# Dispatch sums and combine weights computed beside the expert weights' stream, and a reordered second attention layer

## The chip, the cores and the metric

The program runs on one core of one Trainium2 chip. The metric is the device time of one execution in microseconds (us). Engines are named as in the profile: PE (TensorE), DVE (VectorE), ACT (ScalarE), POOL (GpSimd) and SP (SyncE, which here only issues DMAs).

## The reference

Everything is float32. A graph attention network of two layers comes first, then a soft mixture of 64 experts, each with a residual:

```python
x = x + gnn(layernorm(x))            # 1250 nodes, 768 features, 40000 edges + self loops
x = x + ffn(layernorm(x))
# gnn: layer 1 has 8 heads of 96 features, then elu, layer 2 has 1 head of 768
# ffn, with n = 64 experts of p = 16 slots, d = 768, hidden h = 1536:
logits = einsum('md,npd->mnp', x, phi_n)        # 1250 x 1024
D = softmax(logits, axis=nodes)                 # dispatch
C = softmax(logits, axis=slots)                 # combine
Xs = einsum('md,mnp->npd', x, D)                # the slots' inputs
hdn = gelu(layernorm(Xs) * g + b) @ w1 + b1 ... # exact gelu after w1 and b1
Ys = hdn @ w2 + b2
Y = einsum('sd,ms->md', Ys, C)
```

`w1` is 64 x 768 x 1536 and `w2` 64 x 1536 x 768, in float32 some 604 MB together.

## The kernel before, in words

One hand-scheduled program for each engine; semaphores carry every dependence, and each engine works strictly in the order written. Node tiles are 125 rows, 10 of them (`NT`). The 1024 slots are 8 groups (`ST`) of 8 experts (`GE`), so 128 slots each.

The stages, in order of time. (1) Edge counts and the first layer's projection. (2) First layer's attention in 16 blocks (8 heads times 2 halves of the nodes), 10 units each: ACT `upper` and `exponential`, POOL `add`, DVE `weighted`, PE `gather` (L1428). (3) The second layer: `terms2(n)` (L1457) makes the attention terms of half `n` of the nodes, `project(i)` (L1468) the features of tile `i`, `elu` on DVE (L1101) finishes the last blocks of layer 1 (`sums_out`, `below` on ACT feed it), `gather2` (L1505) sums over neighbours. (4) The logits, tile by tile: `flip_x` (L1548) turns the normalised tile, `product` (L1556) multiplies it by `phi`, `turn_l` (L1563) turns the logits so that DVE's `node_max` (L1227) can take maxima over nodes, DVE's `slot_softmax` (L1219 to L1223) and ACT's `combine_exp` make the combine weights, and `turn_c` (L1570) turns these for `CT`. POOL keeps copies of tile and logits (`keep_x`, `keep_l`). (5) The dispatch, group by group, after a matmul that spreads the maxima (L1594): DVE `less` (L1260), ACT `disp` (exp, L851), PE `sums` (L1607, 20 matmuls), DVE `inputs` (L1267 to L1278, a layer norm), PE `flip` (L1615), DVE `gain` (L1283, L1285) into `XGT`. (6) The experts: for each group `up` (L1659, weights `w1`), `turn_h` (L1670), `hidden` (ACT copy L877, DVE bias L1314, ACT gelu L883), `down` (L1679 for the bias, L1686 for `w2`), `results` (L1321), then the combine: `combine_part` (L1647) on PE and `onto` (L1327) on DVE, 20 of each.

The expert weights pass through a ring of 3 slots (`RING`); a use fills one slot with two DMAs of 1.5 MB, there are 12 uses (`USES`) in a phase, and 16 phases (`up` and `down` of 8 groups). SP fetches into a slot when PE has given it back (`w_used`). The order of phases on PE is `up(0)`, `up(1)`, `down(0)`, `up(2)`, `down(1)` and so on, so `hidden` of a group runs while PE works on another group's `down`. The first three fetches wait for stage 5 (`ds_ready`, `xs_psum`), since the ring lies on `XH2`. The small DMA of `fb2` (`fetch_b2`) waits for `ys_ready` and stands ahead of that group's `w2` fetches in SP's queue. A fp32 matmul shows as two records in the trace, so x24 is 12 matmuls.

## Time and profile before

| what | value |
|---|---|
| median of 3 runs | 2585.76 us (2585.12 to 2588.86) |
| profiled execution, its own time | 2586.9 us |
| its span in the trace | 2585.2 us |
| mean granted clock of PE | 0.852 |
| busy share of the span | PE 70%, PEld 31%, DVE 31%, ACT 18%, POOL 15% |
| chain that ended last | DMA 43%, PE 32%, DVE 5%, ACT 4% |
| weights' DMAs | x384 of 1536.0 KB, HBM read 638.80 MB in all |

The profile divides the span into 40 slices of 64.6 us; the chain that ended last is followed back from the last instruction through whatever released each step.

### The profile page before, as it was taken

To read this page: it belongs to the slowest core of one execution; us is meant where nothing else is said; L and a number is where in the kernel's file an instruction comes from. 1 tells how busy PE (TensorE), PEld (TensorE's weight loads), DVE (VectorE), ACT (ScalarE), POOL (GpSimd) and SP (SyncE) were. 2 spreads that over 40 slices of the span, in tenths; PEclk is the share of its full clock that TensorE was granted. 3 is DMA by queue.
4 is the path that set the end of the run, shared out by engine and by line. 5 is a ranking of instruction groups with operands and counts; after the bars stand their busy time and mean duration, and the time that the engine had idled before them with its cause. 6 is when DMAs were issued, how large, how long until landed. Compare 5 with 4: busy or idle time off the path is not lost.

```text
span 2585.2 us, 24507 instructions
## 1 busy us (share of the span) xinstructions
PE 1821.7 (70%) x8949; PEld 793.9 (31%) x8949; DVE 808.5 (31%) x1377; ACT 452.7 (18%) x658; POOL 375.7 (15%) x303
## 2 busy tenths in 40 slices
PE   0798477778999898975566666666656666666666
PEld 0454244345656454531111111211211211112112
DVE  4898899994324222430000100101101001001002
ACT  0001687884321132300000000000000000000000
POOL 4000777774230010000000000000000000000000
PEclk9999788888899998987777977877878878778779
DMA  5001012211040000059999999999999999999988
GB/s 113 1 0 54 26 53 61 63 48 34 30 121 1 0 0 0 0 226 425 425 425 425 425 425 425 425 426 426 425 426 426 425 426 426 426 426 425 426 350 327
DMA packets 133931, 647.40 MB, mean 250 GB/s; under 512 B 19142, under 2 KB 22214, under 8 KB 133873
## 3 DMA queue, kind: packets, MB, share of 16 engines
q1 hardware_dynamic: 133873, 646.65, 61.8%
q8 instruction: 33, 0.54, 0.1%
q14 instruction: 25, 0.20, 0.0%
HBM read 638.80 MB, written 3.98 MB: 249 GB/s over the span
## 4 chain that ended last, share of the span: by engine, by line
DMA 43%; PE 32%; DVE 5%; ACT 4%; issue 3%; SPq 1%; POOL 1%; ACTq 0%; DVEq 0%; PEldq 0%
DMA arena<-in_L_ffn_w_dram 42%; PE ps L1686 6%; PE ps L1659 5%; PE ps L1505 5%; PE ps L1607 4%; PE ps L1556 4%; PE ps L1468 3%; PE ps L1428 2%; SPq L477 1%; ACT ps L697 1%; DVE arena L1092 1%; DMA arena<-row_dram 1%; DVE ps L1051 1%; ACT arena L688 1%; PE ps L1457 1%
## 5 line engine op out<-in xcount | busy, mean ns | idle before, releaser
L1686 PE MATMUL ps<-arena 128*32 128x384 f32 x3072 | 411.2, 699 | 271.0 <-DMA arena<-in_L_ffn_w_dram 271.0
L1659 PE MATMUL ps<-arena 128*32 128x512 f32 x2304 | 358.1, 770 | 238.4 <-DMA arena<-in_L_ffn_w_dram 233.3
L1686 PEld LDWEIGHTS ps<-arena 128*32 128x32 f32 x3072 | 118.9, 145 | 556.6 <-DMA arena<-in_L_ffn_w_dram 351.8
L1428 PE MATMUL ps<-arena 125*97 125x313 f32 x640 | 229.4, 505 | 59.8 <-DVE arena L1092 55.7
L1327 DVE TENSOR_TENSOR arena<-ps,arena 125x384 f32<-125x384 f32 x160 | 89.3, 558 | 503.1 <-PE ps L1647 495.2
L552 POOL TENSOR_TENSOR arena<-arena 125x626 f32<-125x626 f32 x160 | 221.6, 1408 | 48.0 <-ACT arena L688 39.3
L1659 PEld LDWEIGHTS ps<-arena 128*32 128x32 f32 x2304 | 78.5, 132 | 487.1 <-DMA arena<-in_L_ffn_w_dram 307.0
L1321 DVE COPY arena<-ps 128x768 f32<-128x768 f32 x8 | 7.7, 959 | 607.4 <-PE ps L1686 607.4
L618 POOL COPY arena<-arena 128x1250 f32 (+1 forms) x8 | 9.8, 1227 | 1217.8 <-PE ps L1647 1217.8
L1428 PEld LDWEIGHTS ps<-arena 125*97 125x97 f32 x640 | 112.8, 191 | 162.9 <-DVE arena L1092 72.9
L1092 DVE SCALAR_TENSOR_TENSOR arena<-ps,arena 125x626 f32<-125x626 f32 x160 | 128.3, 804 | 28.3 <-ACT ps L697 28.3
L697 ACT ACTIVATE ps<-arena 125x626 f32<-125x626 f32 x160 | 124.5, 778 | 58.7 <-DVE arena L1092 45.5
L1505 PE MATMUL ps<-arena 125*125 125x384 f32 (+1 forms) x400 | 130.4, 486 | 0.8 <-ACT arena L720 0.8
L877 ACT COPY arena<-ps 128x1536 f32<-128x1536 f32 x8 | 11.5, 1439 | 677.6 <-PE ps L1659 677.6
L688 ACT ACTIVATE arena<-arena 125x626 f32<-125x626 f32 x160 | 128.2, 803 | 0.0
L1647 PE MATMUL ps<-arena 128*125 128x384 f32 x320 | 124.2, 514 | 1.1 <-DVE arena L1321 1.1
L883 ACT ACTIVATE arena<-arena 128x768 f32<-128x768 f32 x16 | 12.6, 834 | 630.4 <-PE ps L1686 627.9
L1051 DVE SCALAR_TENSOR_TENSOR ps<-arena,ps 125x626 f32<-125x626 bf16 x128 | 111.2, 868 | 2.2
L1607 PE MATMUL ps<-arena 125*128 125x384 f32 (+1 forms) x320 | 106.8, 494 | 4.1 <-ACT arena L851 4.1
L1556 PE MATMUL ps<-arena 128*125 128x512 f32 x240 | 105.6, 597 | 0.0
L1373 PE MATMUL ps<-arena 125*125 125x500 f16 x320 | 79.4, 397 | 23.7 <-DVE arena L980 23.7
L980 DVE TENSOR_SCALAR arena<-arena 125x500 f16<-125x500 f16 x320 | 86.8, 346 | 18.2 <-PE ps L1373 18.1
(198 smaller groups left out, 1565.0 us busy)
## 6 DMA issues: line engine op xcount, KB each, us to landing
arena<-in_L_ffn_w_dram SPq DMA_DIRECT2D x384, 1536.0 KB, 15.6
arena<-in_x_dram SPq DMA_DIRECT2D x2, 3360.0 KB
arena<-al_dram SPq DMA_DIRECT2D x16, 313.0 KB, 3.8
arena<-row_dram SPq DMA_DIRECT2D x16, 312.5 KB, 3.7
arena<-in_L_gnn_W_dram SPq DMA_DIRECT2D x12, 384.0 KB, 5.8
arena<-row_dram SPq DMA_DIRECT2D x16, 273.4 KB, 4.3
out_dram<-arena SPq DMA_DIRECT2D x5, 672.0 KB
arena<-in_L_ffn_phi_dram SPq DMA_DIRECT2D x1, 3072.0 KB, 28.9
```

Source lines behind the costliest of these rows:

```text
L552: g.tensor_tensor(RL[u % 4], RL[u % 4], R2B[b % 3][0:NP, :], ALU.add).then_inc(summed, 1)
L688: a.activation(RL[u % 4], ADB[b % 2][0:NP, :], ACT.Relu, scale=1 - SLOPE, bias=ALSU[:, k, h:h + 1]).then_inc(upper_ready, 1)
L697: a.activation(XB[u % 2], two(RL[u % 4]), ACT.Exp, bias=ALSL[:, k, h:h + 1]).then_inc(e_ready, 1)
L1051: v.scalar_tensor_tensor(out=MAXB, in0=edges, scalar=al, in1=MAXB, op0=ALU.add, op1=ALU.max).then_inc(max_step, 1)
L1092: v.scalar_tensor_tensor(out=two(PR[u % 3]), in0=XB[u % 2], scalar=1.0, in1=two(CNT3[:, k, base:base + HSP]), op0=ALU.min, op1=ALU.mult).t ...
L1428: last = m.matmul(OUTB[:, f, :], H1[:, k, b % HEADS, :], PR[u % 3][:, HS2 * f:HS2 * f + HS2], start=(k == 0), stop=(k == NT - 1))
L1505: last = m.matmul(ps[0:NP, 4 + 2 * s + f, 0:HALF + f], P2[k][:, NP * i:NP * i + NP], H2[:, k, f * HALF:f * HALF + HALF + f], start=(k == 0 ...
L1556: last = m.matmul(ps[0:NP, 2 + 2 * s + f, :], XCT[s][:, k, :], PHT[:, k, 512 * f:512 * f + 512], start=(k == 0), stop=(k == KD - 1))
L1607: last = m.matmul(ps[:, 2 * p + f, 0:HALF + f], DC[p][:, k, :], XH2[:, k, f * HALF:f * HALF + HALF + f], start=(k == 0), stop=(k == NT - 1))
L1647: m.matmul(ps[0:NP, 5 + n % NPB, 0:HALF], CTC[:, NP * i:NP * i + NP], YS[:, f * HALF:f * HALF + HALF], start=True, stop=True).then_inc(par ...
L1659: last = m.matmul(ps[32 * q:32 * q + 32, j, :], XGS[:, k, q, PSLOT * b:PSLOT * b + 32], RG[slot][:, q, 512 * j:512 * j + 512], start=(u == ...
L1686: last = m.matmul(ps[32 * q:32 * q + 32, 3 + f, 0:HALF], HTS[:, 2 * k + j, q, PSLOT * b:PSLOT * b + 32], RG[slot][:, q, D * j + HALF * f:D ...
```

## The change

**Experts (stages 4 to 6).** Only slot group 0 is dispatched ahead of the stream. `sums(s)` of groups 1 to 7 now stands inside phases 0 to 6, one node tile's two matmuls after each use; `flip`, `gain`, `inputs`, `less` follow in those phases. The combine weights' exp, their turning (`turn_c`, now 10 transposes of one slot group) and the copy to `CTC` stand in phases 7 to 12, 14 and 15 (`TURNED`), with the 20 `part`/`onto` pairs of the group beside the uses. The division by the row sum moves into `onto`, which becomes a `scalar_tensor_tensor` with `RI`. `CT` and `XH2` are gone: the sums take `X2` as it is, with weights scaled by 1/std, and a last column that holds std. Phases run in the plain order `up(g)`, `turn_h(g)`, `down(g)`. The ring no longer overlaps live data: the first three fetches wait only for the end of `gather2`. `fetch_b2` waits for nothing of its own. All loops of stages 4 to 6 are written out (no `Fori`).

**Second layer (stage 3).** The five tiles of `terms2(0)` are placed in the last two blocks of the attention, one after the gathers of units 1, 4 and 7; `terms2(1)` comes after two projections where it was three; `below(15)` on ACT moves ahead of one projection; DVE's running maximum waits for the last gather (`p_used`).

```diff
+DEFER = ST - 1
+TURNED = {DEFER + g: g for g in range(6)}
+TURNED.update({DEFER + 7: 6, DEFER + 8: 7})
...
-        RG = [at(XH2_OFF + RW * (RING - 1 - s), QUAD, HID) for s in range(RING)]
+        RG = [at(RG_OFF + RW * s, QUAD, HID) for s in range(RING)]
...
 # SP
-                    if isinstance(phase, int) and u == 0:
-                        sp.wait_ge(ds_ready, ST)
-                    elif isinstance(phase, int) and u < RING:
-                        sp.wait_ge(xs_psum, ST + 2)
+                if n == 0:
+                    sp.wait_ge(o2_psum, NT)
+                elif n >= RING:
+                    sp.wait_ge(w_used, n - RING + 1)
...
-                sp.wait_ge(ys_ready, g + 1)
-                sp.dma_start(B2G, fb2[bass.ds(g * GE, GE), :]).then_inc(b2g_in, 16)
+            for n in range(2 * ST * USES):
+                fetch(n)
+                if n % (2 * USES) == USES - 1:
+                    g = n // (2 * USES)
+                    sp.dma_start(B2G, fb2[g * GE:g * GE + GE, :]).then_inc(b2g_in, 16)
...
 # ACT
+            spread(0)
+            act.wait_ge(cmb_psum, 1)
+            a.copy(CMB.rearrange("p (a n) -> p a n", n=512), ps[0:NP, 3:5, :]).then_inc(cmb_stored, 1)
+            dispatch(1)
+            for p in range(2 * ST):
+                if p in TURNED:
+                    combine_out(TURNED[p])
+                if parts_of(p):
+                    combine_exp(TURNED[p] + 1)
+                if p < DEFER:
+                    spread(p + 1)
+                if p % 2 == 0:
+                    hidden(p // 2)
+                if p + 1 < DEFER:
+                    dispatch(p + 2)
+                elif p + 1 == DEFER:
+                    combine_exp(0)
...
 # DVE
+            for p in range(2 * ST):
+                if p < DEFER:
+                    weighed(p + 1)
+                if 1 <= p <= DEFER:
+                    gain(p)
+                if p < DEFER:
+                    inputs(p + 1)
+                if p + 1 < DEFER:
+                    less(p + 2)
+                elif p + 1 == DEFER:
+                    combine_less(0)
+                if parts_of(p):
+                    for n in range(2 * NT):
+                        onto(TURNED[p], n)
+                        if n == NT:
+                            combine_less(TURNED[p] + 1)
+                if p % 2 == 0:
+                    hidden(p // 2)
+                else:
+                    results(p // 2)
...
 # PE
+            def beside(p, u):
+                b = 0 if p % 2 else 3
+                if u == 0 and 1 <= p <= DEFER:
+                    flip(p)
+                if p < DEFER and 1 <= u <= NT:
+                    if u == 1:
+                        pe.wait_ge(dsc_ready, p + 1)
+                    sums(p + 1, b, u - 1)
+                if u == 1 and p in TURNED:
+                    turn_c(TURNED[p], b)
+                if u >= 2 and parts_of(p):
+                    part(TURNED[p], 2 * u - 4)
+                    part(TURNED[p], 2 * u - 3)
...
-            with pe.Fori(0, 2) as t:
-                up(t, t)
-                turn_h(t)
-            with pe.Fori(0, 1) as t:
-                down(t, t + 2)
-            with pe.Fori(0, ST - 2) as t:
-                up(t + 2, t * 2 + 3, t)
-                pe.wait_ge(part_added, t * (2 * NT) + (2 * NT + NPB))
-                turn_h(t + 2)
-                down(t + 1, t * 2 + 4)
+            for g in range(ST):
+                up(g)
+                turn_h(g)
+                down(g)
+            for n in range(2 * NT):
+                part(ST - 1, n)
...
 # PE, second layer, inside the attention's loop over blocks b and units k
+                    if b >= NBLK - 2 and k in (1, 4, 7):
+                        i = 3 * (b - NBLK + 2) + k // 3
...
+                        if i < HT:
+                            terms2((i,))
```

On PE, the end of the attention before (L1428 the gathers, L1457 `terms2`, L1418 and L1434 turn sums and rows, L1468 `project`):

```order
L1418 MATMUL ps<-arena 125x1 x5
L1428 MATMUL ps<-arena 97x313 x4
L1434 MATMUL ps<-arena 10x125
L1428 MATMUL ps<-arena 97x313 x6
L1457 MATMUL ps<-arena 125x2 x30
L1418 MATMUL ps<-arena 125x1 x5
L1434 MATMUL ps<-arena 10x125
L1468 MATMUL ps<-arena 125x384 x36
L1457 MATMUL ps<-arena 125x2 x30
```

and in the changed kernel, the last block and what follows (L1380 gathers, L1395 `terms2`, L1370 and L1386 the turns, L1431 `project`):

```order
L1395 MATMUL ps<-arena 125x2 x6
L1380 MATMUL ps<-arena 97x313 x6
L1370 MATMUL ps<-arena 125x1 x5
L1395 MATMUL ps<-arena 125x2 x6
L1380 MATMUL ps<-arena 97x313 x4
L1386 MATMUL ps<-arena 10x125
L1380 MATMUL ps<-arena 97x313 x6
L1370 MATMUL ps<-arena 125x1 x5
L1386 MATMUL ps<-arena 10x125
L1431 MATMUL ps<-arena 125x384 x24
L1395 MATMUL ps<-arena 125x2 x30
```

The first 30 matmuls of `terms2` went from behind the last gather to between the gathers, and the second 30 stand behind 24 instead of 36 of `project`.

On PE, from the last logits to the first expert phase before (L1563 and L1570 the turns, L1594 the maxima, L1607 `sums`, L1615 `flip`, L1659 `up`; a loop of three rounds lies between the branch rows):

```order
L1563 MATMUL ps<-arena 128x125 x8
L1570 MATMUL ps<-arena 128x125 x8
L1594 MATMUL ps<-arena 125x512 x2
L1607 MATMUL ps<-arena 128x384 x10
L1607 MATMUL ps<-arena 128x385 x10
L1628 UNCONDITIONAL_BRANCH
...
L1628 COMPARE_AND_BRANCH
L1607 MATMUL ps<-arena 128x384 x10
L1607 MATMUL ps<-arena 128x385 x10
L1615 MATMUL ps<-arena 128x128 x12
L1693 UNCONDITIONAL_BRANCH
```

and in the changed kernel, after the first group's sums (L1545 `sums`, L1554 the maxima, L1560 `flip`, L1622 `up`):

```order
L1545 MATMUL ps<-arena 128x384
L1545 MATMUL ps<-arena 128x385
L1554 MATMUL ps<-arena 125x512 x2
L1560 MATMUL ps<-arena 128x128 x6
L1622 MATMUL ps<-arena 32x512 x24
L1545 MATMUL ps<-arena 128x384
L1545 MATMUL ps<-arena 128x385
L1622 MATMUL ps<-arena 32x512 x12
L1545 MATMUL ps<-arena 128x384
L1545 MATMUL ps<-arena 128x385
```

Seven of the eight groups' `sums` and `flip` moved from ahead of `up` to between its uses.

On ACT, one pair of phases before (L877 the copy of the hidden sums, L883 gelu):

```order
L877 COPY arena<-ps 128x1536
L878 REGISTER_ALU
L881 REGISTER_ALU
L883 ACTIVATE arena<-arena 128x48x16 x2
```

and in the changed kernel, phases 0 to 6 (L780 sqrt of `spread`, L801 the copy, L805 gelu, L784 exp of `dispatch`):

```order
L780 ACT_TABLE_LOAD
L780 ACTIVATE arena<-arena 128x1
L801 COPY arena<-ps 128x1536
L805 ACT_TABLE_LOAD
L805 ACTIVATE arena<-arena 128x48x16 x2
L784 ACT_TABLE_LOAD
L784 ACTIVATE arena<-arena 125x1280
```

ACT now changes its function table several times in a pair of phases, and the dispatch exp stands behind the gelu.

## Rows read from the trace of the kernel before

**Rows 1.** The page: DMA share in 40 slices (tenths), and DMA issues by line.

```profile
DMA  5001012211040000059999999999999999999988
arena<-in_L_ffn_w_dram SPq DMA_DIRECT2D x384, 1536.0 KB, 15.6
```

**Rows 2.** Windows: busy us (instructions) of each engine, clock, DMA share, GB/s.

```profile
1310.00:1399.00 89.00, 53.99 (x400) 16.75 (x396) 1.76 (x1) 1.44 (x1) 0.96 (x2) 0.75 1.02 425
1399.00:1488.00 89.00, 58.23 (x344) 16.81 (x340) 12.11 (x21) 1.57 (x2) 1.23 (x1) 0.89 1.02 425
```

**Rows 3.** PE's groups, 584 to 617.2 us: xcount | busy, mean ns | idle before.

```profile
L1428 PE MATMUL ps<-arena 125*97 125x313 f32 x70 | 24.4, 485 | 7.3 <-DVE arena L1092 6.2 <-ACT arena L704 1.0
```

**Rows 4.** Timeline of PE behind the last gather: start us, us, operation, [idle before].

```profile
617.00 10.30 PE L1457 MATMUL ps<-arena 128*125 128x2 f32 x60
```

**Rows 5.** Timeline of PE, one tile of the logits.

```profile
887.04 10.46 PE L1556 MATMUL ps<-arena 128*125 128x512 f32 x24
897.34 1.02 PE L1570 MATMUL ps<-arena 125*128 125x125 f32 x8
898.20 0.80 PE L1548 MATMUL ps<-arena 125*128 125x125 f32 x6
899.64 1.04 PE L1563 MATMUL ps<-arena 125*128 125x125 f32 x8 [0.63 <-ACT arena L828]
900.52 10.46 PE L1556 MATMUL ps<-arena 128*125 128x512 f32 x24
```

**Rows 6.** Timeline of PE, last logits and first dispatch sums.

```profile
1005.01 1.02 PE L1570 MATMUL ps<-arena 125*128 125x125 f32 x8
...
1021.22 28.30 PE L1607 MATMUL ps<-arena 125*128 125x384 f32 x80 [4.12 <-ACT arena L851]
...
1050.02 13.08 PE L1607 MATMUL ps<-arena 125*128 125x384 f32 x40
```

**Rows 7.** Timeline of DVE, last logits and first slot group.

```profile
1009.84 1.19 DVE L1227 TENSOR_REDUCE arena<-ps 128x8 f32<-128x1000 f32 x1
...
1018.38 2.89 DVE L1260 TENSOR_TENSOR arena<-arena 125x1280 f32<-125x1280 f32 x2 [5.60 <-PEq L1598]
...
1038.29 0.16 DVE L1267 RECIPROCAL arena<-ps 128x1 f32<-128x1 f32 x1
...
1042.04 0.68 DVE L1278 TENSOR_SCALAR arena<-arena 128x768 f32<-128x768 f32 x1
```

**Rows 8.** Timeline of PE ahead of the first expert phase.

```profile
1138.12 1.54 PE L1615 MATMUL ps<-arena 128*128 128x128 f32 x6 [6.46 <-DVE arena L1278]
...
1144.78 9.78 PE L1659 MATMUL ps<-arena 128*32 128x512 f32 x72 [5.12 <-POOL arena L614]
```

**Rows 9.** Timeline of PE where the last phase begins, and of SP's issues there.

```profile
2463.60 5.35 PE L1686 MATMUL ps<-arena 128*32 128x384 f32 x32 [3.11 <-DMA arena<-in_L_ffn_w_dram]
...
2481.03 5.35 PE L1686 MATMUL ps<-arena 128*32 128x384 f32 x32 [7.38 <-DMA arena<-in_L_ffn_w_dram]
...
2470.37 73.99 SPq L477 DMA_DIRECT2D arena<-in_L_ffn_w_dram  x24
```

**Rows 10.** The page: instruction DMAs: packets, MB.

```profile
q8 instruction: 33, 0.54, 0.1%
```

**Rows 11.** Groups of DVE: combine adds, and the nearest row of the new form.

```profile
L1327 DVE TENSOR_TENSOR arena<-ps,arena 125x384 f32<-125x384 f32 x160 | 89.3, 558 | 503.1 <-PE ps L1647 495.2
L1172 DVE SCALAR_TENSOR_TENSOR arena<-ps,arena 125x768 f32<-125x768 f32 x10 | 10.2, 1018 | 0.4
```

**Rows 12.** Timeline of all engines from the end of an `up` phase.

```profile
1485.92 2.78 PE L1659 MATMUL ps<-arena 128*32 128x512 f32 x24 [1.50 <-DMA arena<-in_L_ffn_w_dram]
...
1488.85 1.44 ACT L877 COPY arena<-ps 128x1536 f32<-128x1536 f32 x1 [85.51 <-PE ps L1659]
...
1490.34 1.71 PE L1670 MATMUL ps<-arena 128*128 128x128 f32 x12 [1.63 <-ACT arena L877]
...
1492.32 1.76 DVE L1314 TENSOR_TENSOR arena<-ps,arena 128x1536 f32<-128x1536 f32 x1 [7.30 <-PE ps L1670]
```

More of the change, by code:

```diff
@@ L822, in combine_exp, with slot_sum @@
+            def slot_sum(i):
                 act.wait_ge(rm_ready, i + 1)
[L823 to L833 removed]
@@ L853, in spread @@
+            slot_sum(NT - 1)
+            for n in range(2):
+                act.wait_ge(d0_ready, n + 1)
+                a.activation(DC[:, HT * n:HT * n + HT, :], DC[:, HT * n:HT * n + HT, :], ACT.Exp).then_inc(d0_exp, 1)
             def spread(s):
@@ L1288, in body3 @@
-            def body3(t, a, more):
-                c.enter(t, 2 * 7)
-                for s in range(2):
-                    if more:
-                        less(a + (s + 2), s)
-                    inputs(a + s, s)
-                    gain(a + s, s)
-            dve.wait_ge(par_stored, 1)
-            less(0, 0)
-            less(1, 1)
-            c = Chain(dve, input_c)
-            with dve.Fori(0, ST // 2 - 1) as t:
-                body3(t, t * 2, True)
-            c.leave(ST // 2 - 1)
@@ L1341, in _ @@
+            for n in range(2 * NT):
+                onto(ST - 1, n)
         @block.tensor
@@ L1438, in _, with terms2, regrouped @@
                 turn_rows(b)
+            def terms2(tiles):
+                for i in tiles:
+                    for k in range(KD):
+                        last = m.matmul(ps[0:NP, 0, 2 * i:2 * i + 2], O1T[:, k, NP * i:NP * i + NP], W2A[:, k, :, HALF], start=(k == 0), stop=(k == KD - 1))
+                    if i % HT == HT - 1:
+                        last.then_inc(al2_psum, 1)
+            def regrouped(n):
+                for r in range(2):
+                    pe.wait_ge(o1T_in[r], 16 * REGROUPED[r][HEADS // 2 * (n + 1)])
             for b in range(NBLK):
@@ L1574, in _ @@
-            for s in range(2):
-                flip_x(s, s)
-            product(0, 0)
-            with pe.Fori(0, NT // 2 - 1) as t:
-                for s in (1, 0):
-                    i = t * 2 + (2 - s)
-                    flip_x(i + 1, 1 - s)
-                    turn_l(i - 1, 1 - s)
-                    product(i, s)
-                    turn_c(i - 1, 1 - s)
-            turn_l(NT - 2, 0)
-            product(NT - 1, 1)
-            turn_c(NT - 2, 0)
-            turn_l(NT - 1, 1)
-            turn_c(NT - 1, 1)
@@ L1650, in up @@
-            def up(g, phase, beside=None):
-                pe.wait_ge(xgs_ready, g * SUB + SUB)
-                pe.wait_ge(hs_ready, g + 1)
+            flip_x(0)
+            flip_x(1)
+            product(0)
+            for i in range(1, NT):
+                if i + 1 < NT:
+                    flip_x(i + 1)
+                product(i)
+                turn_l(i - 1)
+            turn_l(NT - 1)
+            pe.wait_ge(diag0_ready, 1)
+            pe.wait_ge(ones_ready, 1)
+            m.matmul(ps[0:NP, 2, 0:128], ONES[:, 0:NP], DIAG[:, 0, :], start=True, stop=True).then_inc(cm0_psum, 1)
@@ new lines, in _, with sums @@
+            pe.wait_ge(std_kept, 1)
+            def sums(s, b, k):
+                for f in range(2):
+                    last = m.matmul(ps[:, b + f, 0:HALF + f], DC[:, k, :], X2[:, k, f * HALF:f * HALF + HALF + f], start=(k == 0), stop=(k == NT - 1))
+                if k == NT - 1:
+                    last.then_inc(xs_psum, 1)
+            for k in range(NT):
+                pe.wait_ge(d0_scaled, k // HT + 1)
+                sums(0, 0, k)
+            pe.wait_ge(diag_ready, 1)
+            for f in range(2):
+                last = m.matmul(ps[0:NP, 3 + f, :], ONES[:, 0:NP], DIAG.rearrange("p a b -> p (a b)")[:, 512 * f:512 * f + 512], start=True, stop=True)
```

649 lines of the change are left out of this document (282 added, 367 removed).

## Prediction

> **What bounds the kernel now.** I read the 40 slices first: from the 19th slice on the DMA engines are busy nine tenths or more, and nearly all of it is one transfer, the expert weights, 384 DMAs of 1536 KB [rows 1]. The windows by stage then show what the engines do there: in a phase without combine work PE is busy 54 of 89 us, in one with it 58, while the DMA moves 425 GB/s in both [rows 2]. One use of the ring is two DMAs, 3.146 MB, and 3.146 MB at 425 GB/s is 7.4 us; 192 uses are 1421 us of the 2585. So the end of the program is where the stream can end, and a microsecond matters in two places only: ahead of the first `up`, where the ring's three slots are the most that can be loaded early, and where the stream pauses. Ahead of it the chain of waits is PE's: logits tiles back to back [rows 5], then the dispatch groups back to back, 13.1 us each [rows 6]. The first `up` starts at 1144.78 [rows 8]. All sums below are shifts of that start, plus what changes behind it.
>
> **Second layer.** `terms2(0)` occupies PE for 10.3 us behind the last gather [rows 4]; ACT, DVE and the projections follow only then. After the change its five tiles lie among gathers of the last two blocks, where PE had 7.3 us of idle time in all, nearly all of it waiting for DVE's `weighted` [rows 3]. 10.3 does not fit into 7.3: at least 3.0 us stick out and delay the last gather; I take 3.5, as the gaps don't lie just where the tiles do. The gain is 6.8. It lies between 0 (each tile delays the softmax pipeline by its own length) and 10.3 (all hidden). The later `terms2(1)`, `below` and `elu` edits move work within a stretch where PE has work anyway; they bring DVE's maxima and ACT's exponentials forward, behind which PE still has its projections to do, so I cost them at 0. The wait for `p_used` holds DVE at a moment when `elu(14)` and the row copies have only just ended: 0.
>
> **Logits.** One tile takes 13.48 us, from 887.04 to 900.52: product 10.30, `turn_c` 0.86, `flip_x` about 0.7, then a gap of 0.63 for ACT's copy of logits, and `turn_l` 0.88 [rows 5]. The change drops `turn_c`, and puts `turn_l` of the tile before behind the product, where its copy has long been made, so the gap goes too. What is left is 10.30 + 0.66 + 0.86 = 11.82. Nine periods at 1.66 less give 14.9; an added column copy on DVE ahead of the first tile costs 0.2. Gain 14.7 (between 8, if the gap stays, and 16).
>
> **From the last product to the first sums.** Before it is 16.2 us, 1005.01 to 1021.22 [rows 6]. It held two turns, two copies, a softmax, a full diagonal, a four-record matmul, the two `less` of 1.45 us each and an exp. Now it holds a row maximum, two node maxima of 1.19 [rows 7], one turn, a diagonal of an eighth of the size, one short matmul, `less`, exp and scaling of half a group (about 0.75 us each, half of 1.45). These are about 8.5 us with 2 us of handoffs, 10.5. Gain 5.7, between 2 and 9.
>
> **Dispatch.** Before, first sums to first `up` is 1144.78 - 1021.22 = 123.6 us [rows 6, 8]. Now there is one group: the first group's sums take 28.3 - 13.0 = 15.3 us [rows 6], `inputs` 4.7 (from 1038.29 to 1042.72, and the wait before it) [rows 7], `flip` and `gain` some 4.0, where before it was 6.7 with POOL's copies, from 1138.12 [rows 8]. Together 24.0. Gain 99.6, between 95 and 102. The `flip` waits for nothing else: the maxima for the seven other groups are spread while `inputs` runs.
>
> The first `up` so starts 6.8 + 14.7 + 5.7 + 99.6 = 126.8 us earlier, at about 1018.
>
> **The stream behind it.** The first three uses are loaded in both. What moved into it on PE is 40 records of sums a phase, 13.1 us [rows 6], in phases 0 to 6: 1.3 us after a use of 2.8 to 5.4 us [rows 9, 12], so 4.1 to 6.7 against 7.4. That is hidden by the DMA; without that cover it would be 7 x 13.1 = 92 us. The DVE work (about 10 us a phase) and ACT's (4 us and table changes) have 89 us a phase; rows 2 show 12 and 2 us used. The combine moved to later phases with the same number of matmuls.
>
> One pause goes. Ahead of the last phase, SP waited for `results` in `fetch_b2`, so the weights behind it were issued only at 2470.37: PE starts uses at 2463.60 and 2481.03, 17.4 us apart where 7.4 is the pace [rows 9]. The new `fb2` load has no wait of its own. Gain 10.0 (8 to 10).
>
> The new order adds a bubble on PE at the end of each `up`, since `down(g)` now follows its own `hidden`. From the landing of the last `up` use at 1485.92: the use ends at +2.8, ACT's copy at +4.4, the turn at +6.1, DVE's bias at +8.2 [rows 12], ACT's gelu (1.57 [rows 2]) at about +9.9, the bias matmuls of `down` at +11.5, and its first use gives its slot back at +14.3 fast or +16.9 slow. The DMA meanwhile has two slots in its queue and a third given back at +2.8, so work until +22.2; a DMA that starts on an idle queue takes about 3.3 us more until PE can start (10.7 from SP's issue at 2470.37 to 2481.03, less 7.4), so the slot must be back by +18.9. Slack is 2 to 4.6 us, about 1 less where the last `onto` stands before `turn_h`. I take 0 for it, with up to 3 us a boundary (24 us in all) as the bound. At `down` to `up` there is only `results` in between, 1 us.
>
> A sentence of the Trainium skill bears on that slack: DMA: Bandwidth & Descriptors, Latency and other measured facts, puts a DMA's fixed cost at about 2 us, where this case's rows give 3.3. By the page alone the slack would be 1.3 us larger and the stall less likely; the sum stays the same.
>
> Writing out the loops makes PE's program 2250 matmuls longer. The instruction queues fetched 0.54 MB for the whole program on the larger of them [rows 10]; as much again is 0.54 / 0.425 = 1.3 us of DMA time inside the stream. I take 1.5 lost, between 0 and 3.
>
> The Trainium skill, Runtime: Kernel Launch, Instruction fetch mechanics, says that an engine streams its program in 16 KiB blocks ahead of execution, that this is mostly hidden, and that taken branches are what breaks it. The 33 packets for 0.54 MB agree on the size. By the page the term would be 0 or a small gain and the sum 1.5 us less; no run here shows it yet.
>
> The tail stays: results, 20 parts, output. `onto` becomes a two-operation form; TENSOR_TENSOR over 384 from PSUM takes 0.558, the nearest row of the new form 1.018 for 768 [rows 11], so 0.56 to 0.65 each. 20 of them: 1.0 us lost, between 0 and 2.
>
> **Sum.** 126.8 + 10.0 - 1.5 - 1.0 = 134.3 us less. The profiled execution took 2586.9 us by its own clock, 1.7 more than its span, and 1.1 more than the runs' median. 2586.9 - 134.3 = 2452.6, and against the median 2585.8 - 134.3 = 2451.5. I say 2451.
>
> **Rivals.**
>
> *Boundary stalls* (0.18). The bubble at each `up` end outlasts the queue. For it: the slack is only 2 to 4.6 us and PE is slow just after a pause (5.35 against 2.8 us for a use). Against it: two full slots of 7.4. 2 to 4 us at eight boundaries give 2467 to 2483.
>
> *PE becomes the bound in the sum phases* (0.05). With a slow use of 5.35 and slow sums (2 x 1.3) a use takes 7.95, 0.55 over the pace, 10 uses in 7 phases: 39 us, 2490. Against it: the granted clock is higher in phases with extra matmuls, 0.89 against 0.75 [rows 2], so both slow at once on every use is unlikely.
>
> *The second layer brings nothing* (0.12). If each `terms2` tile pushes the pipeline by its whole length, 6.8 us are lost: 2458. The PR buffers let DVE run ahead, against it.
>
> *Slower than before* (0.02). One mechanism: PE takes its queue in order and waits for `dsc_ready` after the second use of each phase. If the chain sums, `inputs`, `less`, exp, `weighed` for the next group came so late that the ring emptied every time, each phase pays. It decides at 134 us over 15 boundaries, 9 us each. Against it: the chain is some 12 us (4.7, 1.5, 1.3, 1.5 and table loads), begins two uses before the phase ends, and two more uses pass before PE asks.
>
> *The stream isn't the bound any more, or the start moves less* (0.01): within 0.2%, a change that undoes itself.
>
> My own forecast, 2444 to 2460, has 0.62. The range reaches to most of the stall case, up to 2476, and down to 2440, where the second layer gains all 10.3 and the instruction and tail terms are 0 with each stage term near its better end. Faster by over 0.2% (about what a measurement of this kernel can tell from no change) 0.97, within it 0.01, slower 0.02.
>
> **What would show it.** The first `up` near 1018. Tiles of the logits 11.8 us apart. Weights' DMAs at 425 GB/s from then on in every slice, uses 7.4 us apart across both kinds of boundary; a PE wait on the DMA, not the reverse, before the second use of each `down`. Last gather 3 to 4 us later, but the second layer's gathers 7 us earlier. No 17 us gap ahead of the last phase. It would be wrong if the interval of uses after a `hidden` exceeded 7.4, which would show as DMA share below 1 at eight places, or if the sums took twice the time beside the stream that they took alone.

## The result, and the profile after

The changed kernel takes 2509.3 us, median of 4 runs (2502.64 to 2511.76), beside 2587.31 (2585.12 to 2590.07) for the kernel before: ratio 0.9694, 95% interval [0.9671, 0.9717]. It is faster, by 78 us, but the forecast was 2451 with a range up to 2476. The profiled run took 2502.64 us, span 2500.9: 84.3 less than the span before, where 134.3 were forecast, so 50 us of the gain are missing.

The page after: DMA share and GB/s in 40 slices of 62.5 us, and two of the DMA queues (packets, MB, share of 16 engines).

```profile
DMA  5000111111050300399999999999999999999998
GB/s 117 1 0 20 62 53 56 56 55 47 31 125 1 151 0 0 147 416 416 417 416 416 417 411 417 417 412 417 417 404 417 416 416 417 416 410 417 417 413 312
...
q1 hardware_dynamic: 133873, 646.65, 65.1%
q8 instruction: 67, 1.10, 0.2%
```

The same rows of the page before, as far as they weren't shown:

```profile
GB/s 113 1 0 54 26 53 61 63 48 34 30 121 1 0 0 0 0 226 425 425 425 425 425 425 425 425 426 426 425 426 426 425 426 426 426 426 425 426 350 327
...
q1 hardware_dynamic: 133873, 646.65, 61.8%
```

The share of busy DMA is as it was [rows 1], and still the stream is slower: most full slices move 416 or 417 GB/s, where it was 425 or 426. Five dip further, to between 404 and 413; the boundaries below explain them. The same 646.65 MB cost 65.1% of 2500.9 = 1628 us of all sixteen engines instead of 61.8% of 2585.2 = 1598. This is the first missing piece, 30 us. A DMA share of 9 tenths in both can't show it; only GB/s and the packet times do. In the trace's DMA records there are 98368 packets of 6144 bytes, 98304 of which are the weights (192 uses of 512); before, 99.6% of them took 234 ns (mean 234.62), after only 8%, most of the rest 236 to 246 (mean 239.55). 98368 / 16 x 4.93 ns = 30.3 us.

PE at the end of the second layer (L1380 gathers of layer 1, L1395 `terms2`, L1431 `project`, L1467 `gather2`):

```profile
608.89 1.47 PE L1395 MATMUL ps<-arena 128*125 128x2 f32 x12
...
615.31 1.30 PE L1380 MATMUL ps<-arena 125*97 125x313 f32 x4 [0.20 <-DVE arena L1028]
...
618.67 17.34 PE L1431 MATMUL ps<-arena 128*125 128x384 f32 x48
635.85 8.48 PE L1395 MATMUL ps<-arena 128*125 128x2 f32 x60
...
712.84 2.50 PE L1467 MATMUL ps<-arena 125*125 125x384 f32 x7 [0.80 <-ACT arena L661]
```

The windows there, before and after (busy us of PE, PEld, DVE, ACT, POOL, then the granted clock, DMA share, GB/s):

```profile
600.00:617.00 17.00, 13.38 (x48) 6.72 (x47) 8.27 (x12) 12.41 (x18) 11.02 (x8) 1.00 0.13 34
617.00:627.30 10.30, 10.30 (x61) 10.21 (x59) 0.00 (x0) 0.00 (x0) 1.30 (x1) 0.62 0.10 29
629.99:654.80 24.81, 24.81 (x74) 14.17 (x74) 10.36 (x10) 3.89 (x7) 1.51 (x1) 0.94 0.12 32
654.80:665.30 10.50, 10.50 (x61) 10.42 (x59) 0.00 (x0) 0.49 (x1) 0.00 (x0) 0.61 0.00 0
```

```profile
600.00:616.60 16.60, 15.42 (x72) 9.31 (x70) 7.81 (x12) 12.47 (x18) 11.02 (x8) 1.00 0.10 27
635.85:644.30 8.45, 8.45 (x61) 8.40 (x59) 0.00 (x0) 0.49 (x1) 0.00 (x0) 0.76 0.00 0
```

The last gather ends at 616.6, where it was 617.0 [rows 4], and DVE's last twenty `weighted` take 37.1 us from start to start, where they took 37.3: none of the five tiles sticks out. `gather2` starts at 712.84; it was 728.12, so 15.3 less and not 6.8. Before, PE went from the gathers, at a granted clock of 1.00 (2.4 GHz), into `terms2`, and there it was 0.62, between the two levels and nearer to the lower (1.2 GHz is 0.50): 10.3 us for five tiles, 2.06 each. Among the gathers the clock stays at 1.00, and a tile takes 1.37 to 1.47. Five are 7.1 us and fit into the 7.3 of idle time [rows 3].

PE, two tiles of the logits and the start of a third (L1508 `flip_x`, L1517 `product`, L1525 `turn_l`):

```profile
902.20 0.86 PE L1508 MATMUL ps<-arena 125*128 125x125 f32 x6 [2.28 <-DVE arena L1151]
902.90 12.16 PE L1517 MATMUL ps<-arena 128*125 128x512 f32 x24
...
918.19 0.86 PE L1508 MATMUL ps<-arena 125*128 125x125 f32 x6 [2.28 <-DVE arena L1151]
```

DVE beside it (L1155 `slot_max`, L1151 `centred`), and ACT's copy of logits (L756):

```profile
899.11 1.01 ACT L756 COPY arena<-ps 125x1024 f32<-125x1024 f32 x1 [6.91 <-PE ps L1517]
900.15 1.22 DVE L1155 TENSOR_REDUCE arena<-arena 125x1 f32<-125x1024 f32 x1 [11.19 <-ACT arena L756]
...
901.48 0.67 DVE L1151 TENSOR_SCALAR arena<-arena 125x768 f32<-125x768 f32 x1
```

A tile now takes 14.3 us, every third 16.0 (902.20 to 918.19, its product at 12.16 us), where it was 13.48 [rows 5] and 11.82 were expected. The gap of 0.63 is gone, but one of 2.28 stands in front of each `flip_x`: it waits for `centred`, which on DVE stands behind `slot_max` of an earlier tile, and that one waits 11.19 us for ACT's copy of the logits of the product that has just ended. In the slow products PE's granted clock is 0.86 on average (window 902.90 to 914.90), in the others 1.00.

PE from the last product to the first `up` (L1545 `sums`, L1560 `flip`, L1622 `up`):

```profile
1000.92 1.02 PE L1525 MATMUL ps<-arena 125*128 125x125 f32 x8
...
1011.40 15.34 PE L1545 MATMUL ps<-arena 125*128 125x384 f32 x40 [2.63 <-DVE arena L1186]
...
1033.88 6.48 PE L1622 MATMUL ps<-arena 128*32 128x512 f32 x32 [2.11 <-DVE arena L1232]
```

10.5 us from 1000.92 to 1011.40, as forecast; before it was 16.2 [rows 6]. From the first sums to the first `up` 22.5 (24.0 forecast, 123.6 before [rows 6, 8]). `up` starts at 1033.88, not at 1018.

PE at the first boundary from `up` to `down` (L1654), with what ended each wait:

```profile
1111.43 4.40 PE L1622 MATMUL ps<-arena 128*32 128x512 f32 x24 [3.29 <-DMA arena<-in_L_ffn_w_dram]
...
1125.42 4.24 PE L1654 MATMUL ps<-arena 128*32 128x384 f32 x32
...
1141.64 4.48 PE L1654 MATMUL ps<-arena 128*32 128x384 f32 x32 [2.76 <-DMA arena<-in_L_ffn_w_dram]
...
1156.69 5.35 PE L1654 MATMUL ps<-arena 128*32 128x384 f32 x32 [3.24 <-DMA arena<-in_L_ffn_w_dram]
```

The bubble is there, 1111.43 to 1125.42, but PE then works off three full slots, and at 1141.64 it waits for the DMA again. From 1111.43 to 1156.69 it is 45.26 us for six uses, 7.54 each, the same pace as inside a phase, so this boundary does not stall. Others do, a little. A window of 25 us, laid from some 10 us ahead of the bias matmuls of each `down`, shows 416, 417, 402, 407, 386, 416, 400 and 409 GB/s for the eight groups, where the pace is 417: together about 5 us of the stream are missing there. At six ends of `up` in the kernel before it was 424 to 426, the full pace. Nor does the pause of [rows 9] exist any more: the last use of the last `up` starts at 2387.59, the third of the last `down` at 2410.38, three uses in 22.8 us.

| stretch | forecast | measured |
|---|---|---|
| to the first `product` (873.50 before, 857.88 after) | -6.8 | -15.6 |
| first `product` to the end of the last (131.5, 143.0) | -14.7 | +11.5 |
| to the first sums (16.2, 10.5) | -5.7 | -5.7 |
| to the first `up` (123.6, 22.5) | -99.6 | -101.1 |
| `up` to the end (1440.4, 1467.0) | -7.5 | +26.6 |
| sum | -134.3 | -84.3 |

### The profile page after: what moved, and what is told of

Its sections match the earlier page's. It is cut to its first block, busy times and chain, and to the rows that moved or that the text cites. A ratio compares the mean times of both kernels' runs of the same rounds, so it can differ in the third digit from the quotient of the medians.

```text
span 2500.9 us, 22864 instructions
## 1 busy us (share of the span) xinstructions
PE 1773.5 (71%) x8951; PEld 776.5 (31%) x8951; DVE 831.1 (33%) x1378; ACT 480.9 (19%) x687; POOL 348.3 (14%) x272
## 3 DMA queue, kind: packets, MB, share of 16 engines
q1 hardware_dynamic: 133873, 646.65, 65.1%
## 4 chain that ended last, share of the span: by engine, by line
DMA 45%; PE 28%; DVE 6%; ACT 5%; issue 3%; SPq 1%; POOL 0%; DVEq 0%; ACTq 0%
DMA arena<-in_L_ffn_w_dram 44%; PE ps L1654 6%; PE ps L1467 5%; PE ps L1622 5%; PE ps L1517 4%; PE ps L1431 2%; ACT ps L638 1%; PE ps L1380 1%; DVE arena L1028 1%; DVE ps L987 1%; ACT arena L629 1%; SPq L460 1%; PE ps L1545 1%; PE ps L1582 1%; DMA arena<-row_dram 1%
## 5 line engine op out<-in xcount | busy, mean ns | idle before, releaser
L1622 PE MATMUL ps<-arena 128*32 128x512 f32 x2304 | 339.7, 734 | 253.7 <-DMA arena<-in_L_ffn_w_dram 251.6
L1654 PE MATMUL ps<-arena 128*32 128x384 f32 x3072 | 356.9, 621 | 199.7 <-DMA arena<-in_L_ffn_w_dram 199.7
L1259 DVE SCALAR_TENSOR_TENSOR arena<-ps,arena 125x384 f32<-125x384 f32 x160 | 98.8, 618 | 517.0 <-PE ps L1582 514.7
L1380 PE MATMUL ps<-arena 125*97 125x313 f32 x640 | 229.1, 504 | 52.6 <-DVE arena L1028 45.5
L1654 PEld LDWEIGHTS ps<-arena 128*32 128x32 f32 x3072 | 108.3, 133 | 432.5 <-DMA arena<-in_L_ffn_w_dram 250.8
L1622 PEld LDWEIGHTS ps<-arena 128*32 128x32 f32 x2304 | 76.6, 127 | 470.7 <-DMA arena<-in_L_ffn_w_dram 279.5
L569 POOL COPY arena<-arena 128x384 f32<-128x384 f32 x14 | 6.7, 508 | 1200.1 <-PE ps L1622 1069.9
L1380 PEld LDWEIGHTS ps<-arena 125*97 125x97 f32 x640 | 113.1, 190 | 153.8 <-DVE arena L1028 65.6
L1467 PE MATMUL ps<-arena 125*125 125x384 f32 (+1 forms) x400 | 130.4, 486 | 0.8 <-ACT arena L661 0.8
L1545 PE MATMUL ps<-arena 125*128 125x384 f32 (+1 forms) x320 | 126.9, 524 | 2.6 <-DVE arena L1186 2.6
L780 ACT ACTIVATE arena<-arena 128x1 f32<-128x1 f32 x8 | 1.6, 203 | 577.6 <-DVE arena L1212 577.6
L1517 PE MATMUL ps<-arena 128*125 128x512 f32 x240 | 111.9, 625 | 0.0
L916 DVE TENSOR_SCALAR arena<-arena 125x500 f16<-125x500 f16 x320 | 86.8, 345 | 18.3 <-PE ps L1325 18.2
L1467 PEld LDWEIGHTS ps<-arena 125*125 125x125 f32 x400 | 74.3, 187 | 54.3 <-ACT arena L661 1.4
```

The lines of the kernel that those rows point to most:

```text
L1380: last = m.matmul(OUTB[:, f, :], H1[:, k, b % HEADS, :], PR[u % 3][:, HS2 * f:HS2 * f + HS2], start=(k == 0), stop=(k == NT - 1))
L1467: last = m.matmul(ps[0:NP, 4 + 2 * s + f, 0:HALF + f], P2[k][:, NP * i:NP * i + NP], H2[:, k, f * HALF:f * HALF + HALF + f], start=(k == 0 ...
L1517: last = m.matmul(ps[0:NP, 2 + 2 * (i % 2) + f, :], XCT[i % 2][:, k, :], PHT[:, k, 512 * f:512 * f + 512], start=(k == 0), stop=(k == KD - 1))
L1545: last = m.matmul(ps[:, b + f, 0:HALF + f], DC[:, k, :], X2[:, k, f * HALF:f * HALF + HALF + f], start=(k == 0), stop=(k == NT - 1))
L1622: last = m.matmul(ps[32 * q:32 * q + 32, j, :], XGS[:, k, q, PSLOT * b:PSLOT * b + 32], RG[slot][:, q, 512 * j:512 * j + 512], start=(u == ...
L1654: last = m.matmul(ps[32 * q:32 * q + 32, 3 + f, 0:HALF], HTS[:, 2 * k + j, q, PSLOT * b:PSLOT * b + 32], RG[slot][:, q, D * j + HALF * f:D ...
```

## Experiments

The ratios are against runs of the kernel before on the same chip. Its medians there were 2586 to 2588 us. Single profiles differ by some us in the time of the first 600 us, so stretches are compared rather than starts.

**The ring's address.** Theory A: the stream is slower because the ring has another address, 17936 words into the arena instead of 17760. The first run moves it by 64 bytes.

```diff
-        RG_OFF = L_OFF + NT * SLOTS
+        RG_OFF = L_OFF + NT * SLOTS + 16
-        SM = WK + 8583
+        SM = WK + 8599
```

> The changed kernel with the ring of weights and what lies behind it moved up by 16 words (64 bytes), so that a slot starts 128 bytes past a multiple of 256, as in the kernel before; nothing else differs. Theory A (the address of the ring sets the time of a packet): the uses come 7.39 us apart again instead of 7.55, the weights' queue takes about 30 us less of the 16 engines' time, the execution is 28 to 32 us faster than the changed kernel, near 2478. Theory B (work beside the stream on PE, DVE and ACT slows the packets): nothing of that work changes, so the pace stays 7.55 and the time 2505 to 2510. Theory C (the longer program's own instruction DMAs slow the stream): also no change.

```profile
GB/s 118 1 0 9 75 49 53 47 56 55 40 127 1 108 45 0 81 425 423 425 425 412 425 425 423 424 425 425 425 425 424 425 412 425 425 425 425 425 424 300
```

2479.71 us (2474.21 to 2487.03), ratio 0.9598 [0.9577, 0.9618]: 29.6 us less than the changed kernel, for 64 bytes. Full slices are back at 425, apart from two of 412, which are at boundaries.

The opposite, in the kernel before: its ring 64 bytes further.

```diff
+        RG_OFF = XH2_OFF + 16
-        RG = [at(XH2_OFF + RW * (RING - 1 - s), QUAD, HID) for s in range(RING)]
+        RG = [at(RG_OFF + RW * (RING - 1 - s), QUAD, HID) for s in range(RING)]
-        SM = WK + 8536
+        SM = WK + 8552
```

> The kernel before with the ring and what lies behind it moved up by 16 words (64 bytes), to 192 bytes past a multiple of 256; nothing else differs, so it has neither work beside the stream nor a written-out program. Theory A (address): uses 7.55 us apart instead of 7.39, 29 to 31 us slower than before, about 2616. Theories B and C: no change, 2585 to 2590.

```profile
GB/s 112 1 0 51 29 54 55 65 57 28 26 119 0 1 0 0 7 299 417 417 416 417 416 417 417 417 418 417 417 417 418 417 417 417 417 418 417 418 337 322
```

2615.19 us (2610.36 to 2619.83), ratio 1.011 [1.009, 1.013]. So neither the work beside the stream nor the loops written out are what takes the pace to 417: the kernel before has neither and pays 28 us for the same move.

Then three other places: the changed kernel with the ring 48 words further (`+ 48`, `SM = WK + 8631`) and 8 words further (`+ 8`, `WK + 8591`), and the kernel before with 64 words (`XH2_OFF + 64`, `WK + 8600`), a whole 256 bytes.

> The changed kernel with the ring moved up by 48 words (192 bytes), to an exact multiple of 256 bytes. Theory A in the form that a multiple of 128 bytes is enough: the same as with 16 words, 7.39 us a use, about 2478. In the form that every step of alignment counts (the Trainium skill, DMA: Bandwidth & Descriptors, How a descriptor splits into AXI transactions, says that transactions begin at multiples of 256 bytes, so an address off them costs extra beats): faster than with 16 words, by up to 2% of the stream, 28 us, about 2450. Theories B and C: no change against the changed kernel.

> The changed kernel with the ring's base 8 words (32 bytes) higher, so 96 past a multiple of 256 bytes in the arena. Theory G1, every place but the one that is 128 past a multiple of 256 pays the same: packets 239 to 240 ns on average, 7.54 to 7.55 us a use, 2509. Theory G2, the cost grows with the distance from that place: 32 bytes off cost about half of what 64 off cost, 7.47 us a use, 2494. Theory G3, only addresses that are not multiples of 32 or 64 matter in another way: slower still, 7.6 and above.

> The kernel before, with its ring 64 words (256 bytes) higher, where 16 words higher had cost 28 us. Theory A, the address modulo 256 bytes decides: as before, packets of 234 ns, 7.39 us a use, 2587 us, ratio 1.000. Theory B, any move away from the old place costs, by its distance or by what the ring then overlaps: 2615 us or more.

The run with 48 words missed both forms of theory A: 2478 or 2450 was expected and 2505.43 came, which is what theories B and C would have given. Its ring begins at a multiple of 256 bytes inside the arena, and such a place was taken for the aligned one; what was left out was where the arena itself begins. The next run moves only that: the changed kernel with everything at its place in the arena, but the arena itself 64 bytes further. With the arena's full 53200 words (`e6_arena64`) this does not fit, as 212800 bytes are needed and 212768 are left above a base of 16576; so the arena here gives up 16 words at its unused end:

```diff
-        WORDS = 53200
+        WORDS = 53184
+        ctx.enter_context(nc.sbuf_tensor("pad", [128, 16], F32))
         arena = ctx.enter_context(nc.sbuf_tensor("arena", [128, WORDS], F32))
```

> The changed kernel with a tensor of 64 bytes per partition placed ahead of the arena (the arena is 16 words shorter at its unused end), so that all arrays keep their places relative to each other and the ring's base in the arena stays 17936 words, but every absolute address is 64 bytes higher. Theory A1, the absolute SBUF address of the ring decides: packets of 234 ns, uses 7.40 apart, 2480 us, as with the ring alone moved by 16 words. Theory A2, it is where the ring stands relative to the other arrays: nothing changes, 7.55 us a use and 2509 us.

| kernel | ring, bytes in the arena | modulo 256, with the arena's base | packet, mean ns | at 234 ns | full slice, GB/s | median us | ratio |
|---|---|---|---|---|---|---|---|
| before | 71040 | 0 | 234.62 | 99.6% | 425 | 2587.31 | |
| before, 64 words further | 71296 | 0 | 234.67 | 99.6% | 425 | 2587.39 | 1.0003 [0.9993, 1.0012] |
| before, 16 words | 71104 | 64 | 239.15 | 7% | 417 | 2615.19 | 1.011 [1.009, 1.013] |
| after | 71744 | 192 | 239.55 | 8% | 416 | 2509.3 | 0.9694 [0.9671, 0.9717] |
| after, 8 words | 71776 | 224 | 240.42 | 7% | 415 | 2508.82 | 0.9701 [0.9678, 0.9723] |
| after, 16 words | 71808 | 0 | 234.92 | 99.5% | 425 | 2479.71 | 0.9598 [0.9577, 0.9618] |
| after, 48 words | 71936 | 128 | 239.14 | 19% | 416 | 2505.43 | 0.9684 [0.9668, 0.97] |
| after, arena 64 bytes further | 71744 | 0 | 234.91 | 99.4% | 425 | 2479.81 | 0.959 [0.9569, 0.9611] |

What follows: the absolute address decides (theory A1), since the arena's shift alone brings all of it back. The arena begins at byte 16576 of a partition with the 64 bytes ahead of it, so at 16512 without them; with this base, the four fast rings begin at multiples of 256 bytes, and the four slow ones 64, 128, 192 or 224 bytes past one. It is a step, not a slope: 64 bytes off cost as much as 128 (239.15 and 239.14), and 224 hardly more. Theory G2 fell, G1 holds. The Trainium skill, DMA: Bandwidth & Descriptors, How a descriptor splits into AXI transactions, says that an AXI transaction that reads must start at a 256-byte boundary, and that the bytes between the boundary and a start behind it still cost beats of 32 bytes. Here it is the write into SBUF whose place was moved. By the same count a packet of 6144 bytes is 192 beats when aligned and 194, 196, 198 and 199 at 64, 128, 192 and 224 past the boundary, an estimate of 1.0 to 3.6% more. The traces agree on where the boundary is; they show 1.9 to 2.5% more, with less of a slope.

**Order on DVE in the logits.** Theory L: the gap of 2.28 us comes from one line standing ahead of another.

```diff
-                slot_max(i)
                 if i + 2 < NT:
                     centred(i + 2)
+                slot_max(i)
```

> The changed kernel with one edit in DVE's logits loop: the centring of tile i+2 stands ahead of the row maximum of tile i instead of behind it. Theory L (PE waited in each tile for the next centred tile, which stood on DVE behind a maximum that waits for the logits' copy): the gap of 2.28 us before each turn of a tile goes, the tiles come 11.8 to 12 us apart instead of 14.3 to 16.0, the first up phase starts 24 to 27 us earlier than 1033.9, the time falls to 2480 to 2486, pace still 7.55. Rival: the gap is only moved (to the copy of logits on ACT, or the product is slow for want of clock); then the period stays above 13 and less than 10 us are gained.

```profile
902.05 0.80 PE L1508 MATMUL ps<-arena 125*128 125x125 f32 x6
902.69 10.47 PE L1517 MATMUL ps<-arena 128*125 128x512 f32 x24
913.00 1.02 PE L1525 MATMUL ps<-arena 125*128 125x125 f32 x8
...
914.49 10.46 PE L1517 MATMUL ps<-arena 128*125 128x512 f32 x24
```

The gap is gone, tiles follow each other every 11.80 us, and all products take 10.46: the granted clock stays at 1.00. First `product` to the end of the last is 866.67 to 983.14, 116.5 us, 15.0 less than before and 26.5 less than after the change. Time 2482.72 us (2474.68 to 2485.68), ratio 0.9589 [0.957, 0.9609], 26.6 below the changed kernel. The term of the forecast, -14.7, was the price of this kernel and not of the one that was given.

**Both together** (the two diffs above).

> The changed kernel with both earlier edits together: ring base 16 words higher, and centred(i+2) ahead of slot_max(i) on DVE. If the two costs are independent (one lies ahead of the stream, the other is the pace of the stream), they add: 2509 less about 29 (192 uses at 0.15 us) less about 26: 2453 to 2457 us. If the earlier start had only given time to the slow pace (one cost hides the other), the time would be no better than the better of the two alone, about 2480. In the trace: first `up` at about 1016, uses 7.40 apart, logits tiles 11.8 apart.

```profile
1012.66 6.93 PE L1622 MATMUL ps<-arena 128*32 128x512 f32 x48 [2.11 <-DVE arena L1232]
```

2456.22 us is the median of 6 executions. One of them took 6362.43, for which nothing on record gives a cause; the other five took 2448.51 to 2458.53, median 2454.42, and the ratio of 0.9484 [0.9464, 0.9504] goes by these five. The costs add: 54.9 less than the changed kernel, against 29.6 + 26.6 = 56.2 from each alone. It is the best version here.

**The second layer, its two parts undone one at a time.** First the placement: `terms2(0)` behind the last gather again.

```diff
-                    if b >= NBLK - 2 and k in (1, 4, 7):
...
-                            terms2((i,))
+            terms2(range(HT))
             turn_z(NBLK - 1)
```

(ACT's copy of them, `terms2_out(0)`, goes behind the last block with them.)

> The changed kernel with one part undone: the five tiles of terms2(0) stand again behind the last gather, and ACT's copy of them too; the other edits of the second layer stay. Theory S1, all of the 10.3 us that they take were hidden by the change, and the other edits gave the rest of 15.3: the second layer's gathers start 10 us later than in the changed kernel, at about 723, total 2519. Theory S2, the placement gave only the 6.8 that were predicted and the other edits 8.5: about 719.6, total 2516. Theory S3, the others gave nothing and the placement gave all: 728.

```profile
617.52 4.09 PE L1379 MATMUL ps<-arena 125*97 125x313 f32 x12
621.45 8.87 PE L1394 MATMUL ps<-arena 128*125 128x2 f32 x60
...
649.84 9.87 PE L1394 MATMUL ps<-arena 128*125 128x2 f32 x60
...
726.79 3.46 PE L1462 MATMUL ps<-arena 125*125 125x384 f32 x10 [0.80 <-ACT arena L661]
```

2516.41 us (2514.81 to 2518.46), ratio 0.9721 [0.9702, 0.9741], 7.1 above the changed kernel. From the last gather's end to `gather2` it is 105.3 us (621.45 to 726.79), between 111.1 before (617.00 to 728.12) and 96.2 after (616.6 to 712.84). So the placement is worth 9.1 us of this stretch, between the 6.8 of theory S2 and the 10.3 of S1; S3 fell, as the other edits gave 5.8. Then the order: `terms2(1)` behind three projections, `below(15)` and the copies as before.

```diff
 # PE
             project(1)
+            project(2)
             regrouped(1)
             terms2(range(HT, NT))
...
-            project(2)
+            project(3)
 # ACT
-            below(NBLK - 1)
             projected(1)
+            below(NBLK - 1)
+            projected(2)
             terms2_out(1)
```

> The changed kernel with the other part of the second layer's edit undone: terms2(1) stands behind three projections instead of two, ACT's below(15) behind two copies of projections, and the copies stand among the exponentials as before; terms2(0) stays among the gathers. The trace of the run with terms2(0) moved back puts the placement at 9.1 us (105.3 from the last gather's end to the first gather of the second layer, against 96.2). Theory S1, the rest of the 14.9 us is the order's: this stretch takes 96.2 + 5.8 = 102, total about 2515. Rival, the rest came from a warmer clock that the placement brought, and both parts overlap: less than 2 us, 98, total 2511.

```profile
618.70 1.30 PE L1381 MATMUL ps<-arena 125*97 125x313 f32 x4 [0.20 <-DVE arena L1029]
...
622.06 23.39 PE L1432 MATMUL ps<-arena 128*125 128x384 f32 x72
645.29 7.41 PE L1396 MATMUL ps<-arena 128*125 128x2 f32 x60
...
689.45 8.01 PE L1432 MATMUL ps<-arena 128*125 128x384 f32 x24 [1.70 <-ACT arena L661]
...
715.32 5.08 PE L1469 MATMUL ps<-arena 125*125 125x384 f32 x15 [0.80 <-ACT arena L661]
```

2509.71 us (2506.37 to 2513.44), ratio 0.9704 [0.9688, 0.972]. The stretch takes 95.3 us (620.0 to 715.32). So S1 fell: beside the placement the new order is worth nothing, although alone it gave 111.1 - 105.3 = 5.8. By the rows the two overlap in the clock. The gaps of 1.70 and 1.23 for ACT's copies are back in this run, where the changed kernel has 0.28 and 0.20, so 2.4 us; but its three projections take 23.39 us where they took 24.96 before, and `terms2(1)` 7.41 where it took 10.52 before and 8.48 in the changed kernel. The windows show 1.00 in 622 to 645 and 0.88 in `terms2(1)` of this run, where the kernel before had 0.94 and 0.61. What sets the clock's level there was not tested.

```profile
622.06:645.30 23.24, 23.24 (x74) 13.44 (x74) 10.26 (x10) 5.43 (x9) 3.14 (x2) 1.00 0.13 34
645.30:652.70 7.40, 7.40 (x61) 7.31 (x59) 0.00 (x0) 0.49 (x1) 0.00 (x0) 0.88 0.00 0
```

**The pause ahead of the last phase.** The kernel before, with fb2's load behind two uses of the last `w2` (the last round of SP's loop is written out for it).

```diff
-            with sp.Fori(ST - 1, ST) as t:
-                fetch_b2(t)
-                fetch(w2, t, t * 2 + 1)
+            fetch(w2, ST - 1, 2 * ST - 1, range(2))
+            fetch_b2(ST - 1)
+            fetch(w2, ST - 1, 2 * ST - 1, range(2, USES))
```

> The kernel before with one part of the change alone: SP issues the first two uses of the last group's w2 ahead of fb2 of that group, so that the wait for the results of the group before no longer stands ahead of the last phase's weights. The forecast's term: 10.0 us less (the pause of 17.4 us between two uses shrinks to the pace of 7.4), 2577, ratio 0.996. Bounds: 8 to 10, if the two uses of which fb2 now comes behind delay PE's start of the phase by a little. Rival: the bias matmuls, which come first in the phase, now wait for fb2 behind two uses, and PE then has to catch up with three uses in the ring at 5.4 us each against 7.4: gain only 3 to 5, 2583.

```profile
2469.52 0.30 SPq L482 DMA_DIRECT2D arena<-in_L_ffn_b_dram  x1
2469.86 24.24 SPq L477 DMA_DIRECT2D arena<-in_L_ffn_w_dram  x8
...
2478.43 2.90 PE L1679 MATMUL ps<-arena 8*128 8x384 f32 x4 [9.96 <-DMA arena<-in_L_ffn_b_dram]
...
2481.25 7.70 PE L1686 MATMUL ps<-arena 128*32 128x384 f32 x64
...
2490.37 2.79 PE L1686 MATMUL ps<-arena 128*32 128x384 f32 x32
...
2497.61 2.79 PE L1686 MATMUL ps<-arena 128*32 128x384 f32 x32 [2.96 <-DMA arena<-in_L_ffn_w_dram]
```

2581.73 us (2579.26 to 2586.68), ratio 0.9982 [0.9973, 0.9991], some 4.7 us less: the rival's figure and half of the term. The bias matmuls wait 9.96 us for fb2, which now lands behind two uses, so PE gives the first slots back late and the queue still runs dry once. The fourth use starts at 2497.61, where before the third started at 2495.82. The change doesn't do it in this way: it takes the wait away and loads fb2 ahead of the next `up`. In its trace the pause is gone entirely, so the term of 10.0 stands for it, by the trace alone; it was not run by itself in that form.

## Why the prediction was wrong

*What bounds the kernel.* Right: 28.3 us of stream pace came back as 29.6 us of time, and 26.5 us ahead of the first `up` as 26.6.

*The stream's pace: the term that failed, and the largest.* The forecast took the 7.4 us a use from the rows of the kernel before and applied it to a ring that the change had moved. From the fourth use to the last the changed kernel takes 1051.18 to 2478.60, 1427.4 us, and with the ring 16 words further 1048.65 to 2447.72, 1399.1: 28.3 us for 188 uses, 0.15 each. The line `RG_OFF = ...` stood in the diff, and nothing in the rows of before could show its price; no bound was set for it, and none of the rivals named it.

*Logits: wrong in sign, -14.7 against +11.5.* The forecast followed PE's own order and ACT's copy, and found the gap of 0.63 removed. It didn't follow DVE's order to the `centred` that PE's `flip_x` needs. `slot_max`, new in front of it, waits for the copy, which can't be made before the product ends. So DVE starts `centred` 2.6 us after each product. With the lines exchanged the stretch gained 15.0.

*Second layer: mis-sized, -6.8 against -15.6.* The sum took the tiles at the 2.06 us that they cost behind the last gather, at a clock of 0.62. They moved to a place with a clock of 1.00, take 1.4 each and fit into the idle time. Their removal from the path then is 10.9 us and not 6.8 (617.00 to 629.99 before, 620.0 to 622.06 with only the placement), and what follows runs at a higher clock too, another 4 to 5.

*From the last product to the first sums, and the dispatch.* Right: 5.7 for 5.7, and 101.1 for 99.6.

*Boundaries: mis-sized, 0 against about 5.* The bubble was to give the first `down` slot back 14.3 or 16.9 us behind the landing of the last `up` use, and 18.9 was the limit. Both figures start from a last `up` use of 2.8 us. Where that use runs slow, up to 5.35 us, the slot comes back later. The run with the ring 16 words further shows it at the pace of 425 (windows at the boundaries of groups 0, 1 and 5, and PE at that of group 1):

```profile
1109.00:1134.00 25.00, 19.98 (x143) 7.97 (x136) 6.16 (x5) 8.13 (x7) 0.95 (x2) 0.82 1.02 421
1289.00:1314.00 25.00, 19.98 (x138) 7.55 (x130) 5.17 (x4) 8.13 (x7) 0.96 (x2) 0.80 0.96 391
2003.00:2028.00 25.00, 20.74 (x146) 8.43 (x135) 3.37 (x4) 6.84 (x7) 0.96 (x2) 0.81 0.96 394
...
1286.70 5.35 PE L1622 MATMUL ps<-arena 128*32 128x512 f32 x24 [4.40 <-DMA arena<-in_L_ffn_w_dram]
...
1301.53 4.84 PE L1654 MATMUL ps<-arena 128*32 128x384 f32 x32
```

At group 1 the slot is back 19.7 us behind the start of the last `up` use (1286.70 to 1306.37), and 2.0 us of the stream are lost; at group 0 it is 18.3 us and 0.2. All eight lose 4.6 us, 3.8 of it at groups 1 and 5, and 6.0 in the run with both repairs. So the rival of stalls had the right mechanism, but at a few boundaries and not at all eight, and far below its 16 to 32 us. Why the last use is slow at one boundary and not at another was not tested.

*Behind the first `up`, the rest.* The pause was right in the changed kernel, by the trace. PE as the bound fell: PE still waits for the DMA in the phases with sums (2.76 us at 1141.64, 3.24 at 1156.69), and away from the boundaries the stream keeps its full pace. The sums stayed hidden. The instruction DMAs doubled as said, 67 packets and 1.10 MB against [rows 10]; behind the first `up` it is 49 of them in place of 16, and they took 2.9 us of the sixteen engines' time in place of 1.0, near the 1.5 that the sum took. With the good address the fourth to the last use takes 1399.1 us, and before it was 1403.6 (1159.24 to 2562.84) with the pause of 10.0, so 5.5 were added where 1.5 were expected. The 4.6 at the boundaries and these 1.9 come to 6.5, so they cover it to within 1 us; no run takes either away by itself. By the Trainium skill, Runtime: NRT & Kernel Launch, Instruction fetch mechanics, the fetches would have cost 0 or brought a gain; these packets did take engine time, though no run here shows what it cost the program. The three loaded uses lasted 17.3 us to the fourth against 14.5 before, 2.8 lost for the sums beside them.

*Tail.* `onto` takes 618 ns a piece against 558 [rows 11], inside the 560 to 650 given; from the last use to the end it is 22.3 us against 22.4.

```profile
L1259 DVE SCALAR_TENSOR_TENSOR arena<-ps,arena 125x384 f32<-125x384 f32 x160 | 98.8, 618 | 517.0 <-PE ps L1582 514.7
```

*Sum.* With the two faults repaired the kernel takes 2454 us, where 2451 was said, but this nearness is partly luck: its first `up` starts at 1012.66, 5 earlier than forecast, and from there to the end it is 1440.0 us instead of 1432.9, so the second layer's surplus pays for most of what the boundaries cost.

## What to carry to other kernels

Where a diff moves a buffer that a saturated DMA stream writes, its new absolute address belongs to the change: keep it at a multiple of 256 bytes, and compare GB/s of full slices, not the busy share. When an engine's gap is to go, follow every producer of the waiting instruction through its own engine's order, and put the work that feeds the bounding engine ahead of work that waits for its newest result. Price a moved PE instruction at the granted clock of the place where it goes, not of the place it leaves. Where a slack of a few microseconds rests on a piece of work that runs at either of two speeds, work it out for the slow one too.
